# Perceiver block on one core: cross-attention projection with merged key and query stores, whole projection pieces in one slot, maxima turned in slot 2

**Trace summary.** The page is one execution under the profiler, slowest core; times in us unless marked ns, Lnnn a source line. Parts: engine busy times, 40 slices in busy tenths (PEclk is TensorE's granted clock), DMA queues, the critical chain, the costliest instruction groups (busy, mean ns, idle before and its releaser), DMA issues. The chain is left out here.

```text
span 1667.5 us, 30685 instructions
## 1 busy us (share of the span) xinstructions
PE 1502.3 (90%) x12152; PEld 939.7 (56%) x12152; DVE 1047.6 (63%) x1640; ACT 781.1 (47%) x1017; POOL 218.3 (13%) x227
## 2 busy tenths in 40 slices
PE   3557999999999999999998999968597999999999
PEld 2443444454544444444443444444475899999998
DVE  5426454676777777777787887535476655555554
ACT  0221453666666666666675776812371322222221
POOL 3140221222232222223100000002000000000000
PEclk9875575999999999999999998989798899999999
DMA  4599974849767659776485651012431111111100
GB/s 120 182 249 289 225 155 124 173 138 191 198 151 174 148 129 216 161 192 136 114 146 98 94 91 33 2 45 100 133 100 57 47 51 51 51 51 40 35 25 25
DMA packets 127640, 197.58 MB, mean 118 GB/s; under 512 B 13627, under 2 KB 78024, under 8 KB 124424
## 3 DMA queue, kind: packets, MB, share of 16 engines
q1 hardware_dynamic: 127508, 195.79, 49.0%
HBM read 115.67 MB, written 78.77 MB: 117 GB/s over the span
## 5 line engine op out<-in xcount | busy, mean ns | idle before, releaser
L770 DVE TENSOR_REDUCE mx<-psum 128x2 f32<-128x1024 f32 x512 | 624.3, 1223 | 272.0 <-PE psum L561 270.7
L680 ACT ACTIVATE probs<-psum 128x1024 f32<-128x1024 f32 x512 | 524.4, 1025 | 300.4 <-PE psum L574 291.6
L588 PE MATMUL psum<-probs,v_st 128*17 128x256 f32 x4096 | 346.9, 404 | 10.5 <-issue 7.7
L574 PE MATMUL psum<-q_st,k_st 50*128 50x256 f32 x2048 | 270.5, 344 | 21.7 <-DVE flag L829 21.6
L574 PEld LDWEIGHTS psum<-q_st,k_st 50*128 50x128 f32 x2048 | 162.1, 195 | 201.8 <-issue 158.9
L561 PE MATMUL psum<-k_st,q_st 50*128 50x512 f32 x1024 | 235.2, 454 | 24.2 <-DMA q_st<-q_parts 19.5
L1432 ACT ACTIVATE hid<-psum,b_cur 128x512 f32<-128x512 f32 x128 | 88.3, 690 | 251.4 <-PE psum L1400 234.4
L1412 PEld LDWEIGHTS psum<-w_parts,hid_parts 128*128 128x128 f32 x1536 | 185.4, 192 | 0.6
L1412 PE MATMUL psum<-w_parts,hid_parts 128*128 128x256 f32 x1536 | 185.6, 283 | 0.0
L1400 PE MATMUL psum<-x_parts,w_parts 128*128 128x512 f32 x768 | 180.7, 397 | 0.0
L1400 PEld LDWEIGHTS psum<-x_parts,w_parts 128*128 128x128 f32 x768 | 146.7, 192 | 31.0 <-issue 0.3
(11 more groups left out here) (174 smaller groups left out, 1532.0 us busy)
## 6 DMA issues: line engine op xcount, KB each, us to landing
k_st<-k_parts SPq DMA_DIRECT2D x64, 768.0 KB
k_parts<-k_split SPq DMA_DIRECT2D x168, 256.0 KB, 6.3
v_heads<-vals SPq DMA_DIRECT2D x16, 1088.0 KB, 6.1
v_st<-v_heads SPq DMA_DIRECT2D x32, 544.0 KB, 13.4
w<-in_e_w SPq DMA_DIRECT2D x16, 1024.0 KB, 5.2
ctx_a<-in_ctxT SPq DMA_DIRECT2D x32, 256.0 KB, 5.9
ctx_b<-in_ctxT SPq DMA_DIRECT2D x64, 128.0 KB, 5.3
k_parts<-k_st SPq DMA_DIRECT2D x24, 256.0 KB, 7.9
```

Of the source, the lines that this page charges most:

```text
L574: mm = pe.matmul(psum[:, bank("score", p, u) + h, k * T:k * T + T], k_st[b][rows, c * P:c * P + P], q_st[b][rows, :], start=True, stop=True)
L588: mm = pe.matmul(psum[at:at + VW, PV_BANK, 0:T], v_st[b][:, h, c * VW:c * VW + VW], probs[:, u % RING, h, k * T:k * T + T], start=(u == 0) ...
L680: act.activation(probs[:, u % RING], psum[:, at:at + 2, :], ACT.Exp).then_inc(s["exp"], 1)
L770: v.tensor_reduce(mx[:, p % 2, jj, :], psum[:, at:at + 2, :], AX.X, ALU.max).then_inc(s["m_read"], 1)
```

**Old kernel.**

| | before |
|---|---|
| median of 3 runs | 1657.76 us (1655.5 to 1669.73) |
| the profiled execution's own time | 1669.24 us, span 1667.5 us |
| TensorE (PE) busy | 1502.3 us, 90% |
| VectorE (DVE) busy | 1047.6 us, 63% |
| ScalarE (ACT) busy | 781.1 us, 47% |
| GpSimd (POOL) busy | 218.3 us, 13% |
| HBM read, written | 115.67 MB, 78.77 MB |

**Computes.**

```python
x = x + xattn(layernorm(x), ctx)       # x (4, 256, 256), ctx (4, 4096, 192), 16 heads of 16
x = x + causal_attn(layernorm(x))      # rotary, 16 heads
x = x + moe(layernorm(x))              # 8 experts, top 2, hidden 1024

def xattn(query, key_value):
    q = heads(query @ Wq + bq); k = heads(key_value @ Wk + bk); v = heads(key_value @ Wv + bv)
    attn = softmax(clip(q @ k.T * D ** -0.5, -10000, 10000))
    return merge(attn @ v) @ Wo + bo
```

**Change tried.** Keys are stored with both parts side by side, in one transfer per item instead of three; the late keys of batch 0 go out in two transfers, during slots 2 and 6, instead of 24 ahead of the slots. A load takes the two parts, and the high part again. Queries go out in 6 transfers instead of 24, after block 4 instead of block 1. The order of heads inside a projection goes back to the plain one for keys, and GpSimd reorders the query weights. ScalarE's queue issues the weight loads, ScalarE makes some of the splits, and the first two blocks run around the norm. A projection piece runs whole in one slot instead of over three. The maxima are turned in slot 2 instead of 3, and the flag is read after row maximum 3 of the next pair instead of at the start of the period, after row maximum 4.

```diff
-        k_parts = dram("k_parts", (NH, 3 * DH, S), F32)
-        q_parts = dram("q_parts", (NH, QROWS, T), F32)
+        k_parts = dram("k_parts", (NH, DH, 2, S), F32)
+        q_parts = dram("q_parts", (H, QROWS, B, T), F32)
...
-    TURN_SLOT, OUT_SLOT = 3, 7
+    TURN_SLOT, OUT_SLOT = 2, 7
...
-    PIECE_SLOTS = 3
+    piece_at = {slot: (n, k) for n in PIECES for k, slot in enumerate(PIECES[n])}
...
-        STORE_SLOT[item(n, 0)], STORE_SLOT[item(n, 1)] = PIECES[n][0] + 7, PIECES[n][0] + 10
+        STORE_SLOT[item(n, 0)], STORE_SLOT[item(n, 1)] = PIECES[n][0] + 6, PIECES[n][0] + 9
...
-    KEYS_SLOT = {2: 4, 3: 20}
+    KEYS_SLOT = {1: -1, 2: 14, 3: 20}
+    LATE_SLOTS = (2, 6)
...
-            kd = k_parts.rearrange("(b c h) (g d) t -> b c g d h t", b=B, c=FC, g=3)
+            kd = k_parts.rearrange("(b c h) d g t -> b c (h d) g t", b=B, c=FC)
...
-                for g, part in enumerate((0, 1, 0)):
-                    sp.dma_start(kd[n // FIRST, c, g, :, :, bass.ds((n % FIRST) * KB, KB)],
-                                 k_split[:, t % 2, part, :].bitcast(F32)).then_inc(s_store[t % 2], 16)
-
-            def store_late_keys():
-                sp.wait_ge(c_["late_hi"], FIRST)
-                sp.wait_ge(c_["late_lo"], FIRST)
-                for g, part in enumerate((late_hi, late_lo, late_hi)):
-                    for n in range(FIRST):
-                        sp.dma_start(kd[0, 1, g, :, :, n * KB:n * KB + KB], part[:, n].bitcast(F32)
-                                     ).then_inc(c_["late_store"], 16)
+                cols = bass.ds((n % FIRST) * KB, KB)
+                sp.dma_start(kd[n // FIRST, c, :, :, cols], k_split[:, t % 2].bitcast(F32)).then_inc(s_store[t % 2], 16)
+
+            def store_late_keys(g):
+                part, done = ((late_hi, "late_hi"), (late_lo, "late_lo"))[g]
+                sp.wait_ge(c_[done], FIRST)
+                sp.dma_start(kd[0, 1, :, g, :], part[:].rearrange("p n t -> p (n t)").bitcast(F32)).then_inc(c_["late_store"], 16)
...
-                    sp.dma_start(k_st[b][64 * h + 2:64 * h + QROWS, :].bitcast(F32), k_parts[2 * p + h]).then_inc(s_kq[b], 16)
-                    sp.dma_start(q_st[b][64 * h:64 * h + QROWS, :].bitcast(F32), q_parts[2 * p + h]).then_inc(s_kq[b], 16)
+                    both, again = slice(64 * h + 2, 64 * h + 2 + 2 * DH), slice(64 * h + 2 + 2 * DH, 64 * h + QROWS)
+                    sp.dma_start(k_st[b][both, :].bitcast(F32), k_parts[2 * p + h].rearrange("d g t -> (d g) t")
+                                 ).then_inc(s_kq[b], 16)
+                    sp.dma_start(k_st[b][again, :].bitcast(F32), k_parts[2 * p + h, :, 0, :]).then_inc(s_kq[b], 16)
+                    sp.dma_start(q_st[b][64 * h:64 * h + QROWS, :].bitcast(F32), q_parts[2 * (p % 8) + h, :, p // 8, :]
...
-            sp.dma_start(x_sb[:], a["x"].rearrange("(t p) d -> p t d", p=P)).then_inc(q_["load"], 16)
+            sp.dma_start(x_sb[:], a["x"].rearrange("(t p) d -> p t d", p=P)).then_inc(q_["x"], 16)
+            load_context(0)
             sp.dma_start(ident[:], a["ident"]).then_inc(q_["load"], 16)
-            for k, name in enumerate(("xk", "xv")):
-                sp.dma_start(w_a[:, k, :], a[name + "_w"][0:P]).then_inc(c_["w"], 16)
-                for half in range(2):
-                    sp.dma_start(w_b[half * R2:half * R2 + R2, k, :], a[name + "_w"][P:DC]).then_inc(c_["w"], 16)
-                    sp.dma_start(bias[R2 + half:R2 + half + 1, k, :], a[name + "_b"]).then_inc(c_["w"], 16)
-            load_context(0)
+            load_context(1)
...
-            sp.wait_ge(c_["const"], 2)
-            sp.dma_start(q_parts[:, 0:2, :], q_zeros.rearrange("n (r t) -> n r t", r=2)).then_inc(q_["store"], 16)
+            qd = q_parts.rearrange("(c h) r b t -> c r h (b t)", c=FC)
             for n in range(FIRST):
                 load_context(n + XRING)
                 store_keys(n)
                 if n % 2:
                     store_values(n // 2)
-                if n == 1:
+                if n == 4:
                     sp.wait_ge(q_["hi"], 4)
                     sp.wait_ge(q_["low"], 4)
-                    for first, part in ((2, 0), (2 + DH, 0), (2 + 2 * DH, 1)):
-                        for c in range(FC):
-                            for b in range(B):
-                                dst = q_parts.rearrange("(b c h) r t -> b c h r t", b=B, c=FC)[b, c, :, first:first + DH, :]
-                                src = q_split[:, part, 2 * c + b // 2, (b % 2) * T:(b % 2) * T + T]
-                                sp.dma_start(dst, src.bitcast(F32)).then_inc(q_["store"], 16)
-            sp.wait_ge(q_["store"], 16 * (3 * FC * B + 1))
+                    for c in range(FC):
+                        high = q_split[:, 0, 2 * c:2 * c + 2, :].bitcast(F32).rearrange("p n t -> p (n t)")
+                        rest = q_split[:, 1, 2 * c:2 * c + 2, :].bitcast(F32).rearrange("p n t -> p (n t)")
+                        for g in range(2):
+                            sp.dma_start(qd[c, 2 + g:2 + 2 * DH:2], high).then_inc(q_["store"], 16)
+                        sp.dma_start(qd[c, 2 + 2 * DH:QROWS], rest).then_inc(q_["store"], 16)
+            sp.wait_ge(q_["store"], 16 * (3 * FC + 1))
             stored(FIRST, 4)
             load_keys(0)
             load_values(0)
-            sp.wait_ge(s["ones"], 2)
-            ones_rows(1)
-            load_keys(1)
-            load_values(1)
-            store_late_keys()
+            sp.wait_ge(s["ones"], 1)
+            sp.wait_ge(s["ones_b"], 1)
             for g, r, jj in slots():
                 if g in context_at:
                     load_context(context_at[g])
+                if g in LATE_SLOTS:
...
             def later_block(g):
-                for n, starts in PIECES.items():
-                    for k, first in enumerate(starts):
-                        rel = g - first
-                        if not 0 <= rel < PIECE_SLOTS:
-                            continue
...
-                        if k < 2:
-                            keys_piece(n, k, psum[:, PROJ_BANK, :], range(2 * rel, min(2 * rel + 2, 5)))
-                        else:
-                            values_piece(n, k - 2, psum[:, PROJ_BANK, :], range(4 * rel, min(4 * rel + 4, 10)))
+                if g not in piece_at:
+                    return
+                n, k = piece_at[g]
...
+                if k < 2:
+                    keys_piece(n, k, psum[:, PROJ_BANK, :], range(5))
+                else:
+                    values_piece(n, k - 2, psum[:, PROJ_BANK, :], range(10))
...
-            norm_pe(pe)
-            pe.wait_ge(c_["wp"], 9)
+            pe.wait_ge(c_["w_low"], 5)
+            pe.wait_ge(c_["wc"], 4)
             pe.wait_ge(c_["const"], 5)
             first_block(0)
+            pe.wait_ge(q_["load"], 16 * 3)
+            norm_pe(pe)
+            first_block(1)
             products()
...
+            for k, name in enumerate(("xk", "xv")):
+                act.dma_start(w_a[:, k, :], a[name + "_w"][0:P]).then_inc(c_["w"], 16)
+                for half in range(2):
+                    act.dma_start(w_b[half * R2:half * R2 + R2, k, :], a[name + "_w"][P:DC]).then_inc(c_["w"], 16)
+                    act.dma_start(bias[R2 + half:R2 + half + 1, k, :], a[name + "_b"]).then_inc(c_["w"], 16)
+            act.wait_ge(c_["w"], 16 * 10)
+            act.copy(w_hi[:], w_a).then_inc(c_["wc"], 1)
+            act.copy(w_twice[0:R2], w_b[0:R2]).then_inc(c_["wc"], 1)
+            act.copy(w_last[0:R2], w_b[0:R2]).then_inc(c_["wc"], 1)
+            act.wait_ge(c_["w_low"], 3)
+            act.copy(w_last[R2:R2 + 1], bias[R2:R2 + 1]).then_inc(c_["wc"], 1)
...
+            def take_flag(p):
+                v.wait_ge(s["turned"], p + 1)
+                v.tensor_reduce(flag[FLAG_ROW:FLAG_ROW + 1, (p + 1) % 2:(p + 1) % 2 + 1],
+                                psum[FLAG_ROW:FLAG_ROW + 1, bank("turn", p, 0), FLAG_AT:FLAG_AT + 4], AX.X,
+                                ALU.max).then_inc(s["flag"], 1)
+
             def maxima_of(r, clipped):
 
-                for jj in range(5, UNITS):
+                for jj in range(4, UNITS):
                     if real(r):
                         row_max(r, jj)
                     if clipped:
-                        clamp(r - 1, jj - 5)
+                        clamp(r - 1, jj - 4)
                     if jj == OUT_SLOT and real(r - 2):
                         finish(r - 2)
                 if real(r):
                     chain_first(r)
-                for jj in range(5):
+                for jj in range(4):
                     if real(r + 1):
                         row_max(r + 1, jj)
+                    if jj == 3 and real(r):
+                        take_flag(r)
                     if clipped:
-                        clamp(r - 1, jj + UNITS - 5)
+                        clamp(r - 1, jj + UNITS - 4)
...
-            v.wait_ge(q_["load"], 16 * 4)
```

(194 more changed lines are left out.)

30 lines of the change are left out of this document (3 added, 27 removed).

**Outcome.** New time over old: 0.970, so faster.

The changed kernel took 1610.46 us (median of 4; 1603.18 to 1620.31) against 1657.18 us (median of 4 runs of the kernel before, one more than in the table above): ratio 0.970, 95% interval [0.964, 0.977], so 46.7 us faster. The profiled execution after took 1603.18 us (span 1601.0 us). The ratios here leave out disturbed executions; the medians and ranges have all.

What follows compares the result with a forecast made beforehand. The prediction took the lead-in, with its half-clock slots after, and TensorE in the steady stretch to bound the kernel: 1657.76 - 25 (lead-in) - 12 (clock) - 3 (turn) = about 1618 us, range 1575 to 1652.

Steps and rivals of the forecast that it cites:

- The direction, and the time of 1618 us: Whole kernel: predicted about 1618 us from 1657.76; faster by over 1% 0.79, within 1% 0.15.
- Lead-in, forecast 25 us: Before the first maxima product near 130 us: fewer key bytes, earlier start, query and late key stores moved; 25 us gained.
- Fewer stored key bytes: Lead-in: two key copies written instead of three, 2.1 MB of 6.3 MB less before the first scores; 7 to 10 us.
- The other term: Lead-in: statistics and weight splits start on fewer loads, query stores no longer block key stores; some 15 us more.
- Clock, forecast 12 us: From 130 to 220 us slots run at half clock; a shorter starved stretch should shorten that, 12 us gained.
- Whole pieces leave TensorE's work unchanged: Steady stretch, bound by TensorE: whole pieces in one slot leave its work unchanged.
- The way to the other side: Pieces no longer fill gaps between slots: 0.4 us lost on each of 96, lead-in gaining nothing; about 1696 us, chance 0.06.
- The turn in slot 2: Steady stretch: turning one slot earlier moves the flag read one row maximum earlier as well; 3 us gained.
- The flag wait: Steady stretch: totals 20.5 us; most should remain, since the flag read moves earlier with the turn.

**Why the prediction was right, and which of its steps were not.**

The 46.7 us have two causes. The larger is a lead-in that ends earlier: the first row maximum starts at 101.4 instead of 132.3 us. The other is TensorE's clock, which is at 1.2 GHz for less of the time when projection pieces run whole. The split is an estimate at equal clock. The kernel before took 1626.0 us in an execution with a mean clock of 0.943 (as a share of 2.4 GHz) and 1687.0 us in one with 0.902; in time at half clock (twice the missing share of the span) that is 185 and 330 us, so 61 us for 145 us, or 0.42 us for each, and 46 executions of all the kernels together give the same. With that taken out, the changed kernel is left with 1526 us and the kernel before with 1551 to 1554. So 25 to 28 us are not clock, most of them the lead-in and 1 to 6 us shorter periods with whole pieces, and 19 to 22 us of the medians' 46.7 are clock. The Trainium skill, "TensorE: Matmul & The Clock Gate", section "Terms", puts the penalty at the throttled time times the missing share of the clock, 0.5 at half rate; the 0.42 measured agrees roughly.

**The direction, and the time of 1618 us: right.** The gain was forecast as 40 us and came to 46.7. The lead-in was sized well, the clock by 7 to 10 us too small and put down to the wrong thing, and 3 us from the turn were not seen. That the time came within 8 us is partly luck, since the median depends on the clocks that a few executions happen to get.

**Lead-in, forecast 25 us: right in kind and size.** The first row maximum came 30.9 us earlier, of which some 5 us is clock (43.3 us at half clock ahead of it in the trace before, 31.4 after). But the two terms don't add up as they were forecast. Fewer stored key bytes (forecast 7 to 10 us) moved the first row maximum by 7.4 us when done alone in the old kernel, as forecast, but the whole time by nothing that could be measured (1651.9 against 1653.3 us). In the new order the two copies matter: with three copies put back there, the kernel took 1646.4 us, at equal clock 1552 us, like the kernel before, because TensorE waited 63.4 us instead of 22.6 for the loads of the first pairs. The other term (an earlier start and query stores out of the way, forecast 15 us) was larger at the first row maximum. The key copy of block 0 starts at 20.6 us instead of 36.1, 15.5 us earlier; that part is read from the traces and was not run alone. With the 24 query stores put back behind block 1, the context of block 4 came late again and the first row maximum moved from 101.4 to 113.8 us, by 12.4 us; of these only about 5 us reached the time at equal clock.

**Clock, forecast 12 us, put down to a shorter starved stretch (the time around the first pairs when TensorE waits for transfers): the step that failed.** What goes with the clock is the pieces. In two runs only they were changed. Spread again in the changed kernel, whose starved stretch is as short (TensorE busy 9.97 of 30 us from 70 us on, against 9.98), two of four executions fell to mean clocks of 0.899 and 0.894 and took 1667.3 and 1677.3 us. Run whole in the old kernel, starved as long as before (TensorE busy 15.8 of 40 us from 110 us on), all four had 0.932 to 0.945, with a median of 1626.4 us, while four of seven executions of the old kernel beside them had 0.902 to 0.923, with a median of 1653.3 us. Over all runs, the 24 executions of kernels with whole pieces had mean clocks of 0.927 to 0.953, and 14 of 23 executions with spread pieces had 0.925 or less. So whole pieces make the executions with a low clock rare; among executions with clocks of 0.931 or more the old kernel showed no difference (ratio 0.993, 0.982 to 1.004).

The stretch that the forecast named does not show it. Pairs 1 to 4 gained 42.4 us between the two traces (161.0 to 118.6 us), and with whole pieces alone in the old kernel they took 121.6 us. But with spread pieces these pairs took 122.2 us in a trace of the changed kernel and 124.6 us in one of the old kernel with two key copies, so the 161.0 us belong to that execution and not to every one with spread pieces. Nor is starvation without effect: with three key copies put back beside whole pieces, the half clock lasted 105.8 of the first 300 us instead of 64.9. Where the executions with the lowest clocks lose it is open, since none below 0.918 was traced, and so is why the pieces matter. The Trainium skill, "TensorE: Matmul & The Clock Gate", Part 1, says that activity releases the throttle; the trace doesn't show that plainly: from 150 to 190 us the old kernel's TensorE was recorded busy for 39.83 of 40 us at 0.50 throughout, and with whole pieces it was busy less, 34.74 us, at 0.79.

**"Whole pieces leave TensorE's work unchanged" was wrong in small.** At full clock a period with pieces took 28.6 us instead of 29.1 when whole pieces alone were put into the old kernel: 0.5 us in each of 18 periods, 9 us in these traces. At equal clock the whole time fell by about 6 us there, and rose by about 1 us when the pieces were spread again in the changed kernel. **The way to the other side, 38 us lost because pieces no longer fill gaps, did not happen**: the lead-in gained, and periods with whole pieces are no longer.

**The turn in slot 2, forecast 3 us gained: none seen.** Periods of the changed kernel take 28.8 to 28.9 us, longer than the 28.6 us of whole pieces with the turn in slot 3. TensorE's waits from 300 to 720 us, with whole pieces alone in the old kernel (turn in slot 3), then in the changed kernel:

```profile
PE psum L572 <- DVE flag L826: 15.8, 15, 1.1
...
PE psum L597 <- DVE mx L767: 0.2, 1, 0.2
```

```profile
PE psum L594 <- DVE flag L819: 14.8, 14, 1.1
PE psum L619 <- DVE mx L785: 5.6, 14, 0.6
```

The flag wait stays about 1.05 us a period, as argued, and the earlier turn adds 0.4 us a period of waiting for VectorE's maxima. It was not run alone, so that it costs the 0.2 us a period is inferred. Beside spread pieces the earlier turn did not cost anything: the flag wait was 0.6 us a period in the kernel before (8.5 us, 14 times) and 0.4 us with pieces spread again in the changed kernel (5.1 us, 13 times), and periods took 29.1 and 29.0 to 29.1 us. So it is whole pieces that raise the flag wait to 1.05 us, which the prediction did not foresee.

**What to carry to other kernels.**

Read the granted clock beside the busy share: in the trace before, two stretches of 10 us that both say "TensorE busy 10.00 us" held 61 products at 0.50 and 95 at 1.00. Judge a change by several executions with their clocks, and not by one pair of traces: a stretch that looked 42 us shorter was as short in other executions without the change that was held to explain it. Where products of another shape are spliced into a stream, try them in one run as well as spread. And don't price a store by its bytes alone: a third less of key bytes gave nothing alone and some 26 us in the changed order of transfers, while 24 transfers moved out of the way gave 12 us of lead-in, of which about 5 us reached the time.

**What was not expected of the hardware.**

The clock stayed at 1.2 GHz for 112.6 us on end (109.5 to 222.1 us of the trace before), and in the last 60 us of that, from 160 us on, TensorE was recorded as busy almost without a gap (29.83 of 30 us, then 30 of 30). The longest such stretch ahead of 300 us was 64.9 and 75.1 us in the other two traces with spread pieces and 37.5 to 75.1 us in the six with whole pieces. The same kernel, unchanged, took 1626 to 1689 us from one execution to the next, its mean clock falling from 0.943 to between 0.902 and 0.907.
